# Routing each finished token tile inside the convolution loop, with the residual re-tiled through HBM so that two kernels fill one tile

**Trace summary.** The page is one execution under the profiler, slowest core; times in us unless marked ns, Lnnn a source line. Parts: engine busy times, 40 slices in busy tenths (PEclk is TensorE's granted clock), DMA queues, the critical chain, the costliest instruction groups (busy, mean ns, idle before and its releaser), DMA issues. The chain is left out here.

```text
span 2174.5 us, 27886 instructions
## 1 busy us (share of the span) xinstructions
PE 1928.8 (89%) x10065; PEld 1429.9 (66%) x10066; DVE 1089.8 (50%) x1572; ACT 776.6 (36%) x1334; POOL 449.0 (21%) x379
## 2 busy tenths in 40 slices
PE   2889888888689999999988999954699999999996
PEld 1333333332368888888876778843589898889875
DVE  5777777786332323223336674546344444444442
ACT  2366666666521212112114332212333233333331
POOL 3121221100000000000006888830210202220211
PEclk7699999999889999999999999986799999999998
DMA  6233233320110100100007888954343424542431
GB/s 191 58 67 63 61 73 68 72 54 11 59 58 0 58 0 0 58 0 0 0 2 204 248 249 243 274 172 182 109 111 105 110 70 127 145 129 72 132 93 20
DMA packets 93292, 203.59 MB, mean 94 GB/s; under 512 B 17160, under 2 KB 27496, under 8 KB 93192
## 3 DMA queue, kind: packets, MB, share of 16 engines
q1 hardware_dynamic: 82648, 181.07, 29.2%
q0 software_dynamic: 8960, 18.89, 4.6%
q10 hardware_dynamic: 1584, 2.36, 0.5%
HBM read 151.13 MB, written 27.52 MB: 82 GB/s over the span
## 5 line engine op out<-in xcount | busy, mean ns | idle before, releaser
L360 ACT ACTIVATE a_weights<-a_score_ps 128x512 f32<-128x512 f32 x468 | 254.1, 595 | 164.3 <-PE a_score_ps L615 155.8
L445 DVE TENSOR_REDUCE a_maxima<-a_ring 128x2 f32<-128x1024 f32 x256 | 300.3, 1218 | 22.2 <-PE a_ring L587 22.1
L1352 PE MATMUL c_y<-c_toeplitz,c_kv_hi 128*128 128x512 f32 (+2 forms) x768 | 213.0, 358 | 2.4 <-ACT c_v_t L1177 1.3
L957 DVE TENSOR_TENSOR f_inter<-f_silu,f_gu_ps 128x512 f32<-128x512 f32 x64 | 44.0, 688 | 319.3 <-ACT f_silu L876 319.3
L1854 DVE TENSOR_TENSOR e_inter<-e_silu,e_unit 128x320 f32<-128x320 f32 (+1 forms) x88 | 50.8, 578 | 269.6 <-PE e_unit L1924 248.7
L876 ACT ACTIVATE f_silu<-f_gu_ps 128x512 f32<-128x512 f32 x64 | 38.3, 598 | 377.5 <-PE f_gu_ps L999 377.5
L1924 PE MATMUL e_unit<-e_x_hi,e_gu_hi 128*128 (+1 forms) x704 | 160.0, 350 | 13.0 <-issue 13.0
L1775 POOL DMA_INDIRECT out<-e_y,r_add_rows x40 | 64.7, 1618 | 509.3 <-DVE e_y L1871 500.5
L1352 PEld LDWEIGHTS c_y<-c_toeplitz,c_kv_hi 128*128 128x128 f32 x768 | 134.6, 189 | 48.1 <-issue 20.2
L1227 POOL TENSOR_TENSOR c_kv<-c_v_t,c_x_rows 128x512 f32<-128x512 f32 x128 | 148.1, 1168 | 54.5 <-PE c_y L1356 45.6
L1924 PE MATMUL e_unit<-e_x_hi,e_gu_lo 128*128 (+1 forms) x704 | 158.9, 348 | 0.0
(11 more groups left out here) (253 smaller groups left out, 3549.9 us busy)
## 6 DMA issues: line engine op xcount, KB each, us to landing
r_raw<-in_experts SPq DMA_DIRECT2D x64, 768.0 KB, 4.3
c_x_spread<-in_ctx_heads SPq DMA_DIRECT2D x128, 256.0 KB, 4.2
c_toeplitz<-k_split SPq DMA_DIRECT2D x32, 512.0 KB, 6.1
f_raw<-in_ffn SPq DMA_DIRECT2D x16, 768.0 KB, 6.7
conv_rows<-c_summed SPq DMA_DIRECT2D x32, 256.0 KB, 5.9
a_ctx_raw<-in_ctx SPq DMA_DIRECT2D x8, 512.0 KB, 3.5
a_stack0q<-a_qk_hi SPq DMA_DIRECT2D x64, 64.0 KB, 2.3
a_stack1k<-a_qk_hi SPq DMA_DIRECT2D x64, 64.0 KB, 2.3
```

Source lines behind the costliest of these rows:

```text
L360: act.activation(weights[:, step % 2, 2 * u + half, :], score_ps[:, (2 * pair + half) % BANKS, :], ACT.Exp, scale=SCALE).then_inc(exp_done, 1)
L445: dve.tensor_reduce(maxima[:, h // 8, :, h % 8 // 2, tc], unit_banks(("max", m, i)), AX.X, ALU.max).then_inc(taken, 1)
L957: dve.tensor_tensor(inter[:, par, :], silu[:, par, :], gu_ps[:, bank(g, t, m), 1, :], ALU.mult).then_inc(mult_done, 1)
L1352: pe.matmul(y[:, mc * P:T], products[:, h % 2, mc, cols], toeplitz[:, slot, part, 0:T - mc * P], start=(mc == k == 0), stop=False)
```

**Timings so far.**

| | us |
|---|---|
| Median of 3 runs | 2170.13 (2168.22 to 2175.26) |
| Profiled execution | 2176.28 |
| Span of the profiled core | 2174.5 |
| TensorE matmul busy | 1928.8 (89%) |
| VectorE busy | 1089.8 (50%) |
| ScalarE busy | 776.6 (36%) |
| GpSimd busy | 449.0 (21%) |
| Mean granted TensorE clock | 0.94 |

**Computes.**

```python
def _L1_xattn_ref(v, k, bias, x1, x2, num_heads):      # v = layernorm(x); x1 = x2 = ctx
    H = D // num_heads                                  # 32 kernels, 8 channels each
    kv = vr[:, :, :, None, :] * x2r[:, :, None, :, :]
    y = irfft(rfft(kv, 2L) * rfft(k, 2L))[..., :L]      # causal convolution with kernel h
    y = y + kv * skip
    return jnp.einsum('bhijl,bhil->bhjl', y, x1r)       # 8 output channels of each kernel
def _L1_ffn_ref(x, gate_kernel, w0, w1, wo):            # x = layernorm(x)
    gate_logits = x @ gate_kernel                       # 8 experts
    w, i = top_k(gate_logits, 2); w = softmax(w)
    return sum over the two experts of w * (silu(x @ w0) * (x @ w1)) @ wo
x = x + _L1_xattn_ref(_layernorm(x), L1_xattn_k, fside_S2_0, ctx_2048, ctx_2048, 8)
x = x + _L1_ffn_ref(_layernorm(x), L1_ffn_gate_kernel, w0, w1, wo)
```

**Change tried.** The first MLP also stores its residual to HBM (`mid`). The convolution loads it back tile by tile in another order of rows: a tile is now 16 channels of each of the 8 batches, which is what two kernels make. The sum of two kernels fills all 128 rows of one PSUM bank, with a second layout of `pick` for the odd kernel, and VectorE adds that bank to the tile directly; `conv_rows`, its stores and its loads are gone. The skip term is worked on once in two kernels, for all 32, where it was once in each of the first 16; the normalization's scale and shift are moved to the new order by eight small matmuls. A finished tile is stored to `out`, normalized, stored to `xn_rows`, turned and scored in the following kernels; after each four tiles their choice, counting and marks of the table are made in the loop, on VectorE (`choose`, `place`, `mark` and others) and TensorE (`count_tokens`, `grow_table`). What is left behind the loop, in `route_last`, is the last tile and the last group of four. The convolution's inputs take the room of the experts' weight ring, whose first four chunks are still loaded behind the loop. The experts use the identity made earlier, and TensorE reads its first branch value ahead of turning the tokens.

```diff
--- before.py
+++ after.py
+                if mid is not None:
                     for t in range(NB):
                         sp.wait_ge(added, TB * (last + t + 1))
-                        sp.dma_start(out.rearrange("b (cc p) t -> p (b cc) t", p=P)[:, t * TB:(t + 1) * TB, :],
-                                     residual[:, t * TB:(t + 1) * TB, :]).then_inc(stored, 16)
-                    sp.wait_ge(stored, 16 * NB)
+                        sp.dma_start(mid.rearrange("b (cc p) t -> p (b cc) t", p=P)[:, t * TB:(t + 1) * TB, :],
+                                     residual[:, t * TB:(t + 1) * TB, :]).then_inc(mid_stored, 16)
...
+def mixed_rows(tensor, n):
+
+    return bass.AP(tensor.tensor, ROWS * n * T, [[C * T, B], [T, ROWS], [1, T]])
...
+    def spread_of(self, dve, residual, n):
+
+        par = n % 2
+        self.after(dve, dve.bn_stats(self.stats[:, par, :], residual[:, n, :]))
+
+    def aggregate(self, dve, n):
+        dve.bn_aggr(self.meanvar[:, n % 2, :], self.stats[:, n % 2, :]).then_inc(self.aggr_done, 1)
+
+    def deviation(self, act, n):
+        par = n % 2
+        if n == 0:
+            act.wait_ge(self.ident_ready, 3)
+        act.wait_ge(self.aggr_done, n + 1)
+        act.activation(self.std[:, par:par + 1], self.meanvar[:, par, 1:2], ACT.Sqrt, bias=self.eps[:, :]).then_inc(self.std_done, 1)
+
+    def invert(self, dve, n):
+        par = n % 2
+        dve.wait_ge(self.std_done, n + 1)
+        if n >= 2:
+            dve.wait_ge(self.xn_done, n - 1)
+        self.after(dve, dve.reciprocal(self.rstd[:, par:par + 1], self.std[:, par:par + 1]))
+        dve.scalar_tensor_tensor(self.shift[:, par:par + 1], self.meanvar[:, par, 0:1], -1.0, self.rstd[:, par:par + 1],
+                                 ALU.mult, ALU.mult).then_inc(self.shift_done, 1)
+
+    def normalize(self, act, residual, n):
+        par = n % 2
+        act.wait_ge(self.shift_done, n + 1)
+        if n >= 2:
+            act.wait_ge(self.xn_stored[par], 16 * (n // 2))
+            act.wait_ge(self.turned, n - 1)
+        act.activation(self.xn[:, par, :], residual[:, n, :], ACT.Identity, bias=self.shift[:, par:par + 1],
+                       scale=self.rstd[:, par:par + 1]).then_inc(self.xn_done, 1)
+
+    def turn(self, pe, bank, n):
+        if n == 0:
+            pe.wait_ge(self.ident_ready, 2)
+        pe.wait_ge(self.xn_done, n + 1)
+        for tc in range(TC):
+            mm = pe.transpose(bank[:, tc * P:(tc + 1) * P], self.xn[:, n % 2, tc * P:(tc + 1) * P], self.ident[:, :])
+        mm.then_inc(self.turned, 1)
+
+    def take_turn(self, act, bank, n):
+        act.wait_ge(self.turned, n + 1)
+        if n:
+            act.wait_ge(self.logits_full, n)
+        act.activation(self.xn_t[:, :], bank, ACT.Copy).then_inc(self.turn_taken, 1)
+
+    def score(self, pe, bank, n):
+
+        if n == 0:
+            pe.wait_ge(self.gate_landed, 16)
+        pe.wait_ge(self.turn_taken, n + 1)
+        for dc in range(TC):
+            mm = pe.matmul(bank[:, 0:EXPERTS], self.xn_t[:, dc * P:(dc + 1) * P], self.gate[:, dc, :], start=(dc == 0), stop=(dc == TC - 1))
+        mm.then_inc(self.logits_full, 1)
+
+    def take_logits(self, dve, bank, n):
+        dve.wait_ge(self.logits_full, n + 1)
+        dve.tensor_copy(self.logits[:, n, :], bank[:, 0:EXPERTS]).then_inc(self.logits_out, 1)
...
+    def choose(self, dve, g, k):
+
+        tiles = self.tiles(g)
+        left = self.logits[:, tiles, :] if k == 0 else self.rest[:, :, :]
+        best, picked = self.best[:, k, tiles], self.pick[k][:, tiles, :]
+        order = self.order[:, :].unsqueeze(1).broadcast_to([P, GROUP_TILES, EXPERTS])
+        if k == 0:
+            dve.wait_ge(self.logits_out, tiles.stop)
+        self.after(dve, dve.tensor_reduce(best, left, AX.X, ALU.max))
+        self.after(dve, dve.tensor_tensor(self.rank[:, :, :], left, self.over_experts(best), ALU.is_equal))
+        self.after(dve, dve.tensor_tensor(self.rank[:, :, :], self.rank[:, :, :], order, ALU.mult))
+        self.after(dve, dve.tensor_reduce(self.top[:, :], self.rank[:, :, :], AX.X, ALU.max))
+        self.after(dve, dve.tensor_tensor(picked, self.rank[:, :, :], self.over_experts(self.top[:, :]), ALU.is_equal))
+        if k == 0:
+            self.after(dve, dve.scalar_tensor_tensor(self.rest[:, :, :], picked, LOWEST, left, ALU.mult, ALU.add))
+        else:
+            dve.tensor_tensor(self.sel[:, tiles, :], self.pick[0][:, tiles, :], picked, ALU.add).then_inc(self.sel_done, 1)
+            dve.tensor_tensor(self.diff[:, tiles], self.best[:, 1, tiles], self.best[:, 0, tiles], ALU.subtract).then_inc(self.diff_done, 1)
...
+    def count_tokens(self, pe, g):
+
+        tiles = self.tiles(g)
+        book = self.book[:, 0:(GROUP_TILES + 1) * EXPERTS]
+        pe.wait_ge(self.sel_done, g + 1)
+        if g:
+            pe.wait_ge(self.table_taken, g)
+        pe.matmul(book.rearrange("p (t e) -> p t e", e=EXPERTS), self.ones[:, :],
+                  self.base[:, g, :].unsqueeze(1).broadcast_to([P, GROUP_TILES + 1, EXPERTS]), start=True, stop=False)
+        pe.matmul(book[:, 0:GROUP_TILES * EXPERTS], self.triangle[:, :], self.sel[:, tiles, :].rearrange("p t e -> p (t e)"), start=False, stop=False)
+        for t in range(GROUP_TILES):
+            later = GROUP_TILES - t
+            mm = pe.matmul(book[:, (t + 1) * EXPERTS:].rearrange("p (t e) -> p t e", e=EXPERTS), self.ones[:, :],
+                           self.sel[:, tiles.start + t, :].unsqueeze(1).broadcast_to([P, later, EXPERTS]), start=False, stop=(later == 1))
+        mm.then_inc(self.counted, 1)
+
+    def place(self, dve, g):
+
+        tiles = self.tiles(g)
+        place = self.book[:, 0:GROUP_TILES * EXPERTS].rearrange("p (t e) -> p t e", e=EXPERTS)
+        dve.wait_ge(self.counted, g + 1)
+        for k in range(2):
+            self.after(dve, dve.tensor_tensor(self.rank[:, :, :], self.pick[k][:, tiles, :], place, ALU.mult))
+            self.after(dve, dve.tensor_reduce(self.pos[:, k, :], self.rank[:, :, :], AX.X, ALU.add))
+        self.after(dve, dve.tensor_copy(self.pos_int[:, :, :], self.pos[:, :, :]))
+        self.after(dve, dve.tensor_scalar(self.part_int[:, 0, :, :], self.pos_int[:, :, :], P.bit_length() - 1, None, ALU.logical_shift_right))
+        self.after(dve, dve.tensor_scalar(self.part_int[:, 1, :, :], self.pos_int[:, :, :], P - 1, None, ALU.bitwise_and))
+        self.after(dve, dve.tensor_copy(self.slot_tile[:, :, :], self.part_int[:, 0, :, :]))
+        self.after(dve, dve.tensor_copy(self.slot_low[:, :, :], self.part_int[:, 1, :, :]))
...
+    def mark(self, dve, g, k):
+
+        tiles = self.tiles(g)
+        if g:
+            dve.wait_ge(self.table_grown, 2 * g - 1 + k)
+        wide = [P, GROUP_TILES, SLOT_TILES]
+        self.after(dve, dve.tensor_tensor(self.hot_tile[:, k, :, :], self.iota[:, 0:SLOT_TILES].unsqueeze(1).broadcast_to(wide),
+                                          self.slot_tile[:, k, :].unsqueeze(2).broadcast_to(wide), ALU.is_equal))
+        for n, held in enumerate((self.token[:, tiles], self.share[:, k, tiles])):
+            dve.tensor_tensor(self.holds[:, k, :, n, :], self.hot_tile[:, k, :, :], held.unsqueeze(2).broadcast_to(wide),
+                              ALU.mult).then_inc(self.hot_done, 1)
+        dve.tensor_tensor(self.hot_low[:, k, :, :], self.iota[:, :].unsqueeze(1).broadcast_to([P, GROUP_TILES, P]),
+                          self.slot_low[:, k, :].unsqueeze(2).broadcast_to([P, GROUP_TILES, P]), ALU.is_equal).then_inc(self.hot_done, 1)
+
+    def grow_table(self, pe, g, k):
+
+        pe.wait_ge(self.hot_done, 3 * (2 * g + k + 1))
+        for t in range(GROUP_TILES):
+            mm = pe.matmul(self.book[0:2 * SLOT_TILES, self.TABLE], self.holds[:, k, t, :, :].rearrange("p n s -> p (n s)"), self.hot_low[:, k, t, :],
+                           start=(k == t == 0), stop=(k == 1 and t == GROUP_TILES - 1))
+        mm.then_inc(self.table_grown, 1)
+
+    def take_table(self, dve, g):
+
+        grown = self.book[0:2 * SLOT_TILES, self.TABLE]
+        dve.wait_ge(self.table_grown, 2 * (g + 1))
+        if g == 0:
+            dve.tensor_copy(self.table[:, :], grown).then_inc(self.table_taken, 1)
+        else:
+            dve.wait_ge(self.table_taken, g)
+            dve.tensor_tensor(self.table[:, :], grown, self.table[:, :], ALU.add).then_inc(self.table_taken, 1)
...
+        CHOOSE, COUNT, PLACE, MARK, GROW = 11, 12, 13, 14, 15
+
+        def group_at(h, first):
+
+            g, rest = divmod(h - first, 2 * GROUP_TILES)
+            return g if rest == 0 and 0 <= g < ROUTE_GROUPS - 1 else None
...
             def load_tile(n):
+
+                if n == 0:
+                    sp.wait_ge(mid_stored, 16 * NB)
+                    sp.wait_ge(ln.norm_done, TILES)
                 if n >= 2:
                     sp.wait_ge(outer_done, n - 1)
-                b, cc = divmod(order[n], CC)
```

(231 more changed lines are left out.)

447 lines of the change are left out of this document (181 added, 266 removed).

**Outcome.** New time over old: 1.0176, so slower.

The changed kernel takes 2209.88 us (median of 4 runs, 2204.63 to 2211.27) against 2169.53 us for the kernel before: a ratio of 1.0176, 95% interval 1.0152 to 1.0201. It is slower by 40 us, and the forecast was 2154 us.

What follows compares the result with a forecast made beforehand. The prediction took TensorE to bound the convolution loop, busy for all 50.00 us of a stretch at full clock. Its sum was 2170 - 54 - 5 + 34 + 6 + 3 = 2154 us, with a range of 2132 to 2172.

Steps and rivals of the forecast that it cites:

- the routing block: Behind the convolution loop: of 79.6 us, one tile and one group of four remain at about 26 us, so 54 us go.
- the identity and the branch value: At the experts' start: first turn no longer waits for the identity, branch value is read earlier; another 5 us go.
- the small products: In the loop on TensorE: 280 added records for turning, scoring, counting, table, scale and shift at 0.12 us add 34 us.
- the term for VectorE's stalls: In the loop: added work fits on average, but choice, placing and marks add 3 to 4 us in nine rounds; 6 us.
- The strongest way to the other side: In the loop: semaphore hand-overs cost TensorE about 1 us per kernel, loop grows over 75 us, 2185 us; slower outcome 0.10.
- the start: At the convolution loop's beginning: a longer start was claimed to add 3 us.

**Why the prediction was wrong.**

Three terms are used below. TensorE ends its work on each of the 32 convolution kernels with a sum of that kernel's weighed units; a round is the stretch from one such sum to the next, and the loop is measured from the first sum to the last. The group steps are VectorE's choice, placing and marks for four tiles at once. A step is held when it takes longer because GpSimd is at work.

**What held: the part behind the loop.** The forecast took 54 us off for the routing block and 5 us for the identity and the branch value, 59 in all. From the start of the last sum to the experts' first product the time fell from 102.2 to 41.4 us, by 60.8.

**What held: TensorE's own added work.** The forecast put 34 us on the small products (280 records at 0.12 us). Two neighbouring rounds without group work take 8.85 + 10.17 us where the kernel before takes 17.7 on the mean, so 0.68 us more per round, 21 us for the loop. With one operand of the group steps moved to PSUM, first sum to last took 299.2 us against 271.1 before, at full clock in both and with TensorE idle for 1 us or less: 28 us for turns, scores, counts and table together.

**What failed: the term for VectorE's stalls, 6 us.** The step said that VectorE waits 76.9 us for TensorE in 260, so the added work fits on average, and that group work adds 3 to 4 us at once in nine rounds. It names no row for that price. It is about what 18 steps come to at the 0.19 us that a product of 128x32 takes behind the loop, where GpSimd is idle. In the loop a product of 128x32 with both inputs in SBUF took 1.10 us instead of 0.19, and a shift of 128x8 from SBUF to SBUF 1.21 instead of 0.17: each was held until the GpSimd operation in flight ended. VectorE was busy for 238.8 us of the loop, and for 196.6 with the operands in PSUM. A round with choice or placing then needed more of VectorE than its 9 to 10 us. TensorE had no weighed units to sum, stood idle up to 4.6 us at a time, and after each wait of 2.95 us or more the granted clock was 0.50 for a while. These rounds took up to 16.6 us. From first sum to last the loop took 350.8 us as changed and 299.2 us with the operands in PSUM, so the holding cost 52 us where 6 were allowed. Of these, 27 us are TensorE's idle time (27.6 against 0.8), and the other 25 are busy time: as many records took 323.2 us at a mean granted clock of 0.92 and 298.4 at 1.00. The whole kernel showed it: 2209.88 us as changed, 2154.16 us with those operands in PSUM. This is the main cause of the outcome.

The same was seen with steps that do nothing else. Of 108 products of 128x32 added to the kernel before, 45 began while a GpSimd operation ran: they took 1.02 us on the mean and ended 0.045 to 0.054 us after it. The other 63 took 0.19 us.

The Trainium skill states the rule, on the page "SBUF — State Buffer", in "Who interferes with whom": a VectorE instruction with two SBUF inputs contends with a GpSimd instruction that reads SBUF, and the later one waits for the whole of the other. By the same section copies, casts and scalar steps can contend too, under conditions on their operands. The traces agree: 1.10 us with two SBUF inputs and 0.20 us with one in PSUM; 1.21 us for the shift from SBUF to SBUF and 0.17 us with its output in PSUM; 0.18 us for a reduction.

**It could be read from the profile before.** Rows of the kernel before, 1180 to 1440 us, inside the loop:

```profile
L1302 DVE TENSOR_TENSOR residual<-c_outer_skip,residual 128x512 f32<-128x512 f32 x15 | 16.8, 1123 | 0.0
...
L1309 DVE TENSOR_TENSOR residual<-c_back,residual 128x512 f32<-128x512 f32 x8 | 9.9, 1236 | 26.2 <-DMA c_back<-conv_rows 26.2
```

and 1446 to 1536 us, behind it:

```profile
L1309 DVE TENSOR_TENSOR residual<-c_back,residual 128x512 f32<-128x512 f32 x8 | 5.4, 691 | 10.5 <-DMA c_back<-conv_rows 10.5
```

The same add of two SBUF tiles took 1.24 us inside the loop, where GpSimd works, and 0.69 us behind it, where GpSimd is idle. The add of the skip term, with both inputs in SBUF too, took 1.12 us in the loop, and the weighing of a unit, the same size with one input in PSUM, 0.69 us. Of these the prediction used only the last.

**The strongest way to the other side had the right sign for the wrong reason.** The prediction's one way to a slower kernel put a hand-over of about 1 us per kernel on TensorE, on top of the products' own time, and ended at 2185 us. Rounds with all the per-tile hand-overs but no group work grew by 0.68 us, their products' own time included. With the group work moved behind the loop, and all hand-overs of tiles left in it, the kernel took 2193.51 us, and its rounds stayed at 8.85 and 10.17 us. With 108 short products on VectorE added to the kernel before (2171.12 us in the same set of runs), and nothing on TensorE, it took 2220.77 us; with as many reductions of one input, 2180.58 us.

**A small miss: the start, 3 us.** Scale and shift are moved to the new order by sixteen records on TensorE between the first two units. They took 3.46 us, and the granted clock around them was 0.50 to 0.82 where the kernel before had 1.00. The first sum came 6.8 us later into the loop; how this divides between the records and the clock was not measured.

**What stays open.** The two profiled spans differ by 28.4 us and the medians by 40, since the profiled executions took 2204.63 us (median 2209.88) and 2176.28 us (median 2169.53). Why executions of one kernel differ so was not looked into. Of the 28.4 us, 5 lie in the experts, whose code is all but the same. With the group steps' operands in PSUM that part took 626.7 us, as in the kernel before, and with the group work behind the loop 637.2 us. The reason is not known.

**What to carry to other kernels.**

Before moving short VectorE steps from a quiet part of a kernel into a loop where GpSimd works, price them by a row from inside that loop, with the same kinds of operands: a step of two SBUF inputs is worth as much as what is left of the GpSimd operation in flight, however small it is. One input of such a step in PSUM took the hold away, and for a shift, which is held with its one input and its output in SBUF, the output in PSUM did. Together they turned 2209.88 us into 2154.16. A reduction of one SBUF input was not held at all. Judge the room of an engine in the round that gets the work, not over the stage: 77 us of idle time in 260 did not hide 18 held steps in a round of 9 us.

**What the runs showed of the hardware.**

- A VectorE product of two inputs in SBUF that begins while a GpSimd operation runs ends 0.045 to 0.054 us after that operation, however short it is: 1.02 us on the mean for 45 products of 128x32, and 0.19 us for the 63 that began with none running. A chain of them, each waiting for the last, pays again and again.
- A reduction of 128x32 from SBUF is not held: 0.19 us for all 108, though 91 began while a GpSimd operation ran.
- A shift from SBUF to SBUF on 128x8 integers is held too (1213 ns), and the same step with its output in PSUM is not (170 ns).
- Seven stalls of TensorE of 2.95 to 4.55 us in a full loop were each followed by a granted clock of 0.50, although TensorE was busy again; one of 1.19 us was not. The lower clock cost 25 us beside the 27 us of idle time. With the stalls gone the clock was 1.00 from the first sum to the last.
